# First stage of a graph and expert kernel: the hidden activations are split in memory and transposed by DMA

### What does this kernel compute?

```python
x = x + L0_gnn(layernorm(x), adj, ...)
...
def L0_gnn(x, adjacency, epsilon, W1, b1, rms_weight, W2, b2):
    neighbor_sum = einsum('bnm,bmd->bnd', adjacency, x)
    agg = epsilon * x + neighbor_sum
    h = einsum('bnd,dh->bnh', agg, W1) + b1      # D=128 -> H=512
    h = silu(rmsnorm(h, rms_weight))
    return einsum('bnh,hd->bnd', h, W2) + b2     # H=512 -> D=128
```

### Which lines change?

The transpositions by TensorE go. ScalarE now rounds, and VectorE takes the remainder of, the activations where they lie in memory, in token order, into the two halves of one buffer (`A_HALVES`, two buffers of 128x1024 float16). SyncE then issues one transposing DMA per tile, from `A_HALVES` into `A_TURNED` (four buffers, 256 KB each over all partitions), 64 in all. The rounding of tile n waits until the DMA of tile n-2 has landed. TensorE's second product runs four turns behind the hidden product instead of three and waits for that DMA; the residual addition of a group moves from its last turn of the next group to the first turn of the one after. SyncE's body is written out for all groups, with the loads of group g+3 in turn 1. Two PSUM banks (4 and 5) are unused in the stage, and one row buffer moves.

```diff
@@ -217,6 +217,7 @@
 
         a2 = Carve(WORK[:, 0:WORK_A])
         A_XN = [a2.take(PER, D) for _ in range(2)]
+        A_TURNED = [a2.take(2 * CH, P, dt=F16) for _ in range(PER)]
         A_XH = [a2.take(PER, D, dt=F16) for _ in range(2)]
         A_XL = [a2.take(PER, D, dt=F16) for _ in range(2)]
         A_GH = [a2.take(WIDE, dt=F16) for _ in range(2)]
@@ -233,8 +234,7 @@
         hidden_at = a2.at
 
         A_H = [a2.take(HID) for _ in range(4)]
-        A_HH = [a2.take(CH, P, dt=F16) for _ in range(2)]
-        A_HL = [a2.take(CH, P, dt=F16) for _ in range(2)]
+        A_HALVES = [a2.take(2, HID, dt=F16) for _ in range(2)]
         A_JUNK = [a2.take(HID, dt=F16) for _ in range(2)]
 
         rows = Carve(WORK[:, hidden_at:])
@@ -242,7 +242,7 @@
         M_ROWA = rows.take(ROWS_A, dt=F16)[0:2, :]
         EPSI = rows.take(P)
         S_ROWB = a2.take(n_rows - ROWS_A)[0:2, :]
-        M_ROWB = a2.take(n_rows - ROWS_A, dt=F16)[0:2, :]
+        M_ROWB = late.take(n_rows - ROWS_A, dt=F16)[0:2, :]
         assert a2.at <= WORK_A
 
 
@@ -343,6 +343,7 @@
         piece_scaled, piece_lo = sem("piece_scaled"), sem("piece_lo_ready")
 
         load = [sem("load_even"), sem("load_odd")]
+        turned = [sem(f"A_turned_{t}") for t in range(PER)]
         store = [sem("store_even"), sem("store_odd")]
 
 
@@ -352,7 +353,7 @@
             "adjT", "adj_hi", "adj_lo",
             "agg", "agg_hi", "agg_lo",
             "h", "sq", "seps", "rs", "norm",
-            "silu", "hT", "hT_hi", "hT_lo",
+            "silu", "h_hi", "h_lo",
             "y", "x1")}
         B = {k: sem("B_" + k) for k in (
             "mv", "veps", "rstd", "nb", "xn", "xT", "xT_hi", "xT_lo",
@@ -449,7 +450,24 @@
                     sp.dma_start(S_EXP[:, L1_PIECE:, FF + c * D:FF + (c + 1) * D],
                                  ew2_in.rearrange("e (c p) d -> c p e d", p=P)[c]).then_inc(w_experts_l1, 16)
 
-            over_groups(sp, a_load, 4, 0)
+            def a_turn(g, t):
+                n = g.tile(t)
+                sp.wait_ge(A["h_lo"], n + 1)
+                reached(sp, A["y"], n - 3)
+                sp.dma_start(A_TURNED[t], A_HALVES[t % 2].rearrange("p a b -> p (a b)"), transpose=True).then_inc(turned[t], 16)
+
+            def a_body(g):
+                for t in range(PER):
+                    g2, t2 = behind(g, t, 2)
+                    if g2.live():
+                        a_turn(g2, t2)
+                    if t == 1 and g.plus(3).live():
+                        a_load(g.plus(3))
+
+            for n in range(3):
+                a_load(Group(0, n))
+            for n in range(GROUPS + 1):
+                a_body(Group(0, n))
 
             sp.wait_ge(zeroed, 1)
             spare = BLOCKS - TILES
@@ -746,9 +764,10 @@
                     g2, t2 = behind(g, t, 2)
                     if g2.live():
                         n = g2.tile(t2)
-                        act.wait_ge(A["hT"], n + 1)
-                        reached(act, A["y"], n - 1)
-                        nc.scalar.activation(A_HH[t2 % 2], PS[:, 4 + t2 % 2, :].rearrange("p (a b) -> p a b", b=P), ACT.Copy).then_inc(A["hT_hi"], 1)
+                        act.wait_ge(A["silu"], n + 1)
+                        before, tb = behind(g2, t2, 2)
+                        reached(act, turned[tb], before.n * 16 + 16)
+                        nc.scalar.activation(A_HALVES[t2 % 2][:, 0], A_H[t2], ACT.Copy).then_inc(A["h_hi"], 1)
                     if t == 0 and g.plus(1).live():
                         xn_hi(g.plus(1))
                     if t == 1 and g.plus(-1).live():
@@ -1027,7 +1046,7 @@
                     if g1.live():
                         n = g1.tile(t1)
                         dve.wait_ge(A["rs"], n + 1)
-                        reached(dve, A["hT"], n - 3)
+                        reached(dve, A["h_lo"], n - 3)
                         nc.vector.scalar_tensor_tensor(A_H[t1], PS[:, 2 + t1 % 2, :], A_RS[t1 % 2][:, 0:1], RMSW[:],
                                                        ALU.mult, ALU.mult).then_inc(A["norm"], 1)
                     if t == 2 and g.plus(2).live():
@@ -1041,13 +1060,12 @@
                         a_adjlo(up)
                     if g2.live():
                         n = g2.tile(t2)
-                        dve.wait_ge(A["hT_hi"], n + 1)
-                        reached(dve, A["y"], n - 1)
-                        nc.vector.tensor_tensor(A_HL[t2 % 2], PS[:, 4 + t2 % 2, :].rearrange("p (a b) -> p a b", b=P), A_HH[t2 % 2], ALU.subtract).then_inc(A["hT_lo"], 1)
+                        dve.wait_ge(A["h_hi"], n + 1)
+                        nc.vector.tensor_tensor(A_HALVES[t2 % 2][:, 1], A_H[t2], A_HALVES[t2 % 2][:, 0], ALU.subtract).then_inc(A["h_lo"], 1)
                     if t == 1 and up.live():
                         a_deg(up)
-                    if t == 3 and g.plus(-1).live():
-                        a_out(g.plus(-1))
+                    if t == 0 and g.plus(-2).live():
+                        a_out(g.plus(-2))
                     if isinstance(g.n, int) and g.n == GROUPS and t == 0:
                         dve.wait_ge(A["agg"], GROUPS)
                         dve.wait_ge(A["x1"], 1)
@@ -1076,7 +1094,7 @@
             near_lo()
             a_stats(g0.plus(1))
             a_agglo(g0)
-            over_groups(dve, a_body, 2, 1)
+            over_groups(dve, a_body, 2, 2)
 
 
             def b_stats(g):
@@ -1454,8 +1472,7 @@
             def a_body(g):
                 up = g.plus(1)
                 for t in range(PER):
-                    g2, t2 = behind(g, t, 2)
-                    g3, t3 = behind(g, t, 3)
+                    g4, t4 = behind(g, t, 4)
                     if t == 2 and up.live():
                         a_aggregate(up)
                     if g.live():
@@ -1471,22 +1488,14 @@
                         product(dst, (A_GH[g.parity][:, s], A_GL[g.parity][:, s]), (GW1[0][:], GW1[1][:]), start=False).then_inc(A["h"], 1)
                     if t == 0 and up.live():
                         a_transpose(up)
-                    if g2.live():
-                        n = g2.tile(t2)
-                        pe.wait_ge(A["silu"], n + 1)
-                        reached(pe, A["hT_lo"], n - 1)
-                        for c in range(CH):
-                            last = nc.tensor.transpose(PS[:, 4 + t2 % 2, c * P:(c + 1) * P], A_H[t2][:, c * P:(c + 1) * P], IDENT[:])
-                        last.then_inc(A["hT"], 1)
-                    if g3.live():
-                        n = g3.tile(t3)
-                        pe.wait_ge(A["hT_lo"], n + 1)
-                        if t3 == 0:
-                            reached(pe, A["x1"], g3.n - 1)
-                        dst = PS[:, 6 + g3.parity, t3 * D:(t3 + 1) * D]
+                    if g4.live():
+                        pe.wait_ge(turned[t4], g4.n * 16 + 16)
+                        if t4 == 0:
+                            reached(pe, A["x1"], g4.n - 1)
+                        dst = PS[:, 6 + g4.parity, t4 * D:(t4 + 1) * D]
                         nc.tensor.matmul(dst, ONE2[:], brow("gb2", 0, D), start=True, stop=False)
                         for c in range(CH):
-                            last = product(dst, (A_HH[t3 % 2][:, c], A_HL[t3 % 2][:, c]), (GW2[0][:, c], GW2[1][:, c]), start=False, stop=(c == CH - 1))
+                            last = product(dst, (A_TURNED[t4][:, c], A_TURNED[t4][:, CH + c]), (GW2[0][:, c], GW2[1][:, c]), start=False, stop=(c == CH - 1))
                         last.then_inc(A["y"], 1)
 
             g0 = Group(0, 0)
@@ -1550,7 +1559,7 @@
                 if g.plus(-1).live():
                     b_rank(g.plus(-1))
 
-            pe.wait_ge(A["hT_lo"], TILES)
+            pe.wait_ge(A["y"], TILES)
             b_transpose(g0)
             pe.wait_ge(prep_done, 4)
             pe.wait_ge(A["x1"], GROUPS)
```

### Where does the old version spend its time?

The page is one execution under the profiler, slowest core; times in us unless marked ns, Lnnn a source line. Parts: engine busy times, 40 slices in busy tenths (PEclk is TensorE's granted clock), DMA queues, the critical chain, the costliest instruction groups (busy, mean ns, idle before and its releaser), DMA issues. The chain is left out here.

```text
span 872.8 us, 24106 instructions
## 1 busy us (share of the span) xinstructions
PE 719.0 (82%) x7911; PEld 501.9 (58%) x7911; DVE 570.5 (65%) x1894; ACT 525.8 (60%) x1091; POOL 382.4 (44%) x408
## 2 busy tenths in 40 slices
PE   1999999999589999379999934888984799888882
PEld 1566666666333333146666622666773788888882
DVE  4788888886645554535555525999975467666662
ACT  2777777777567776168777714667753355555551
POOL 4565656564206667600000028787611035444444
PEclk9999999999699999679999975566555799999996
DMA  3911110100001111246676721111100888888881
GB/s 89 236 40 36 36 36 18 36 18 2 24 1 37 38 37 41 78 141 232 207 242 225 276 97 43 37 38 34 29 1 0 299 301 308 312 312 312 321 307 36
DMA packets 99701, 107.23 MB, mean 123 GB/s; under 512 B 18444, under 2 KB 63412, under 8 KB 99640
## 3 DMA queue, kind: packets, MB, share of 16 engines
q1 hardware_dynamic: 94576, 97.28, 32.7%
q0 software_dynamic: 4096, 8.40, 3.1%
q10 hardware_dynamic: 968, 0.79, 0.3%
HBM read 20.71 MB, written 14.16 MB: 40 GB/s over the span
## 5 line engine op out<-in xcount | busy, mean ns | idle before, releaser
L563 POOL TENSOR_TENSOR WORK<-WORK,NEGH 128x4 f32<-128x4 f32 (+1 forms) x144 | 115.8, 808 | 205.9 <-DVE WORK L977 131.0
L637 POOL DMA_INDIRECT WORK<-rows_out,POS x64 | 63.5, 993 | 166.2 <-DMA rows_out<-XN 148.7
L916 ACT ACTIVATE PS<-PS 128x512 f32<-128x512 f32 x64 | 37.7, 589 | 81.4 <-PE PS L1422 81.2
L1208 DVE TENSOR_TENSOR XN<-XN 128x512 f16<-128x512 f32 x72 | 49.8, 692 | 55.0 <-ACT XN L837 55.0
L1420 PE MATMUL PS<-WORK,XN 128*128 128x128 f16 (+1 forms) x544 | 79.6, 209 | 0.0
L1421 PE MATMUL PS<-WORK,XN 128*128 128x128 f16 (+1 forms) x544 | 78.9, 207 | 0.0
L1422 PE MATMUL PS<-WORK,XN 128*128 128x128 f16 (+1 forms) x544 | 78.7, 206 | 0.0
L621 POOL DMA_INDIRECT rows_in<-XN,POS x64 | 62.2, 973 | 18.7 <-issue 17.4
L775 ACT ACTIVATE WORK<-X,WORK 128x128 f32<-128x128 f32 x128 | 52.6, 489 | 28.9 <-DVE WORK L993 28.7
L741 ACT ACTIVATE WORK<-PS 128x512 f16<-128x512 f32 x64 | 38.2, 597 | 50.2 <-PE PS L1422 49.7
L834 ACT ACTIVATE XN<-PS,FB 128x512 f32<-128x512 f32 x72 | 48.8, 677 | 30.7 <-PE PS L1422 30.7
(11 more groups left out here) (301 smaller groups left out, 2590.9 us busy)
## 6 DMA issues: line engine op xcount, KB each, us to landing
XN<-WEXP SPq DMA_DIRECT2D x96, 256.0 KB, 2.5
WORK<-WEXP SPq DMA_DIRECT2D x72, 288.0 KB, 2.5
WORK<-WEXP SPq DMA_DIRECT2D x48, 256.0 KB, 2.5
WEXP<-WEXP SPq DMA_DIRECT2D x24, 256.0 KB, 2.4
SLOT<-WEXP SPq DMA_DIRECT2D x24, 256.0 KB, 2.4
XN<-rows_in SPq DMA_DIRECT2D x72, 64.0 KB, 1.8
rows_out<-XN SPq DMA_DIRECT2D x18, 256.0 KB, 2.9
X<-x SPq DMA_DIRECT2D x16, 256.0 KB, 2.7
```

What stands on the lines that cost most here:

```text
L563: nc.gpsimd.tensor_tensor(dst, src, NEGH[:, 0:k], ALU.pow).then_inc(s_out, 1)
L637: nc.gpsimd.indirect_dma_start(out=C_Y[g.parity][:, t], out_offset=None, in_=ROWS_OUT[:, :], in_offset=bass.IndirectOffsetOnAxis(ap=POS[:, ...
L1208: nc.vector.tensor_tensor(S_HL[q.parity][:, c], S_H[:, c], S_HH[q.parity][:, c], ALU.subtract).then_inc(S["h_lo"], 1)
```

### What were the times without the change?

| what | value |
|---|---|
| time, median of 3 | 879.43 us (875.7 to 881.05) |
| the profiled execution's own time | 874.83 us |
| its span | 872.8 us |
| TensorE matmul busy | 719.0 us (82%) |
| VectorE busy | 570.5 us (65%) |
| ScalarE busy | 525.8 us (60%) |
| GpSimd busy | 382.4 us (44%) |
| first and last transposition of the activations (L1479) | begin at 29.7 and 223.0 us |
| mean granted clock of TensorE | 0.878 |

### What was expected?

VectorE was to become the first stage's limit in TensorE's place, at 2.85 us a tile with waits: 16 us saved, about 3 us given back at the stage's end, 879 - 13 = 866 us, range 848 to 908 us.

### Faster or slower?

New time over old: 1.0064, so slower.

The changed kernel takes 883.54 us (median of 15 runs, 880.95 to 886.22) beside 879.15 us for the kernel before on the same chips: a recorded ratio of 1.0064, 95% interval 1.0043 to 1.0084. It is slower by about 5.6 us by this ratio, by 4.4 us by the two medians; 866 us was forecast.

A forecast was written before the change was run, and what follows sets the result against it.

The forecast's parts named there:

- TensorE's freed time: First stage: transpositions hold TensorE 0.62 us a tile; without them it needs about 2.4 us of the 3.1 us tile.
- the end of the stage: End of the first stage: the longer pipeline gives back about 3 us, one more turn with a DMA in it.
- the steady gain: First stage, steady part: a tile falls from 3.1 to 2.85 us; 0.25 us times 64 saves 16 us.
- the way that was named for that side: Buffer loop: transposing DMA takes 5.6 us, loop 3.6 us a tile, kernel 911 us; slower by over 1%: chance 0.32.
- the DMA's own time: Transposing DMA in the first stage: priced by no row; a plain 256 KB transfer lands in 2.7 to 2.9 us.
- the buffer loop: First stage, two buffers: rounding, remainder, hand-overs (about 1.6 us) and DMA fit two tile times; 2.25 us a tile if plain.
- the 4.1 us at which the loop would have bound: First stage's two-buffer loop: longest DMA before it binds at 2.85 us a tile; at 4.6 us the old pace is lost.
- the estimate of what the waits between engines would cost: First stage: in-order waits keep VectorE from filling every gap, raising its 2.65 us a tile to 2.85 us.

### Why was the prediction wrong?

The forecast was 866 us, 13 us faster: 16 us gained by TensorE's freed time, 3 us given back at the end of the stage. The kernel came out about 5.6 us slower, and the main cause of that is a thing the forecast did not have: the first transposing DMA stands behind the weight loads, which stopped the stage once for 11 us. The forecast missed by a second step of the same size: the steady gain, taken as 16 us, was under 4 us. The measured 883.54 us lies inside the forecast's range of 848 to 908 us, but not by the way that was named for that side, a transposing DMA twice as slow as a plain one.

**Missed outright: what is ahead of the DMA in SyncE's program.** The forecast sized the DMA by a plain transfer of 256 KB and put it into a loop with the rounding and the remainder, which share two buffers, in the steady state only. It put nothing for the start of the stage. But SyncE, described above as issuing the input loads and nothing else in this stage, also issues the loads of 4 MB of expert weights there. The first tile's halves were ready at 32.5 us; the DMA was issued at 39.2 us and landed at 46.5 us. TensorE, ScalarE and through them VectorE stood still for over 10 us, once. With the weights spread over later groups and nothing else changed, the DMA went out at 32.4 us, tile 5 started at 36.55 us as before the change, and the kernel took 875.26 us, about 8 us less by the ratios (0.9967 of before, instead of 1.0064). No run separates the later issue (6.7 us) from the slower landing behind the loads under way (4.2 us). The same spreading in the kernel before gave 0.9979 (0.9941 to 1.0017), no sure gain: most of the harm comes from the transposes that queue behind the loads.

**Right: the DMA's own time, and so the buffer loop.** It was feared to be twice a plain one; it lands in 3.1 us (median of 64) beside 2.7 to 2.9 us for plain transfers of that size, under the 4.1 us at which the loop would have bound. From 100 to 200 us ScalarE's rounding, which waits for the buffer, shows no wait for a DMA; TensorE's weight loads wait 5.2 us for turned tiles there, but the matmuls behind them only 0.1 us. The Trainium skill, "Advanced Engine Details and Errata", section X-Bar Transpose (TRN2), says that transpose DMAs are as fast as regular ones. By that rule the loop stays free, and for the landing time the trace agrees with it.

**Right in direction, mis-sized: the steady gain.** The forecast took TensorE's pace of 3.1 us a tile to fall to 2.85 us, with VectorE the limit. TensorE did stop being the limit (40 us hold 33.8 instead of 38.3 us of matmuls). But a group of four tiles went only from 12.49 to 12.20 us, 0.07 us a tile instead of 0.25, and 3.75 us in all instead of 16 (0.073 us times 58 tiles, less 0.5 us that tiles 5 to 8 lost, at the start of which the clock was at its lower level). The step that failed is the estimate of what the waits between engines would cost. Before, TensorE waited 2.4 us in 100 us for the aggregate's remainder and not for the adjacency's; after, it waits 6.8 and 10.8 us for these two VectorE results, and VectorE itself idles 9.1 us for ScalarE's rounding. VectorE is busy 88% and nothing is full. The remainder, now read from memory, also takes 766 instead of 687 ns on average, 0.3 us a group that the forecast had at zero. Two runs took one wait away each. Moving the residual addition into VectorE's gap cut that idle time from 9.1 to 1.5 us in 100 us and the group to 12.05 us; taking the adjacency remainder earlier cut TensorE's wait for it from 10.8 to 4.4 us and the group to 12.13 us. Each time the wait turned up at another hand-over. So no single one of these waits sets the pace. Whether VectorE's sum of work does, or the in-order lists of three engines together, stays open: no run took work off VectorE.

**Right: the end of the stage.** 3 us were forecast for the longer pipeline. From the hidden product of the last tile to its second product the kernel before takes 8.35 us and the one after 11.79 us, 3.4 us more; with the weights spread it is 11.80 us. TensorE's timeline after, at the starts of the last second products, shows the DMA as what it waits for:

```profile
228.29 0.23 PE L1496 MATMUL PS<-BROW,ONE 2*128 2x128 f16 x1 [1.67 <-DMA WORK<-WORK]
...
230.45 0.23 PE L1496 MATMUL PS<-BROW,ONE 2*128 2x128 f16 x1 [1.16 <-DMA WORK<-WORK]
...
233.37 0.28 PE L1496 MATMUL PS<-BROW,ONE 2*128 2x128 f16 x1 [1.65 <-DMA WORK<-WORK]
...
236.01 0.28 PE L1496 MATMUL PS<-BROW,ONE 2*128 2x128 f16 x1 [0.96 <-DMA WORK<-WORK]
```

**The sum.** In the two profiled executions 11.56 - 3.75 + 3.44 = 11.25 us are lost by the last tile, 10.1 us by the next stage's first gelu. The ratio of the runs gives 5.6 us. A second profile of the kernel before reached that gelu 2.3 us later than the first, a difference that was there before tile 4, so the stage's loss is 8 to 10 us there; from the gelu to the end of the span eight profiled executions, of both kinds of kernel, took 630.1 to 634.6 us without an order between the kinds. What makes up the rest of the difference is open.

### What carries over to other kernels?

Before work is moved from a compute engine to a DMA, read the issuing engine's whole program in order, from the start: a DMA in the middle of the dependency chain must not stand behind bulk loads, neither in the issuing order nor among the transfers under way. Taking 0.62 us a tile off the busiest engine is worth that much only if the next engines can follow; when TensorE went from 96% to 84% busy, most of the time turned into waits for VectorE's results (17.6 us in 100 us). Where closing one wait only opens another, as in two runs here, the next thing to test is less work, not another order.

### What did the runs show of the hardware?

A transposing DMA costs its issuer more than a plain one: issuing it holds SyncE for 1.23 us (median of 64), where the plain load of the same 256 KB held it for 0.40 us in the kernel before. It also occupies the DMA engines longer than its landing time suggests. From 120 to 160 us their share went from 0.11 to 0.55 while the rate went from 30 to 115 GB/s: 85 GB/s more for 0.44 of the engines, an estimated 190 GB/s at a full share, where the same estimate for the loads before gives 30/0.11 = 270 GB/s. The Trainium skill, "Advanced Engine Details and Errata", section X-Bar Transpose (TRN2), expects 350 to 400 GB/s of such DMAs. The estimate for this form, 128x1024 float16 from memory to memory, is about half of that; no run here fills the DMA engines with transposes, so the full rate itself is not measured.

In at least two places of each group VectorE and GpSimd hold each other up when both read memory. The timeline of the changed kernel, 160 to 163 us:

```profile
160.69 1.27 POOL L593 TENSOR_TENSOR WORK<-WORK,NOTI 128x512 f32<-128x512 f32 x1
...
161.53 0.97 DVE L1064 TENSOR_TENSOR WORK<-WORK 128x512 f16<-128x512 f32 x1
```

The remainder, 0.69 us elsewhere in the group, takes 0.97 us when it starts inside GpSimd's instruction. The other way round, GpSimd's L604, which starts 0.03 us after another remainder, takes 1.53 us, beside 1.02 us for the same instruction (L586) in the kernel before, where the remainder read PSUM. The Trainium skill, "SBUF — State Buffer", section Who interferes with whom, says that a VectorE instruction with both inputs in memory contends with a GpSimd one that reads memory, that the port pair they share is an exclusive lock, and that the order of issue decides which one is held back. The trace agrees on the order: both of the stretched instructions are the later ones. They are stretched by 0.28 and 0.51 us, somewhat less than the 0.43 and 0.66 us that the first still had to run.

TensorE's granted clock fell in the stall. TensorE stood still from 35.8 to 46.5 us, and the clock was 1.00 up to 36 us, 0.50 (1.2 GHz, the lower of its two levels) from 37 to 50 us, and 1.00 again from 51 us. At 0.50 the hidden product of tile 5 took 1.92 us from its start to the start of the next product, beside 1.07 us for the same matmuls at 151.05 us with the clock at 1.00.
